# Statistics of the late token groups: from ones-matmuls on TensorE to batch statistics on VectorE

## What was changed

VectorE computes mean and variance of a late group with batch statistics, from an added float32 input, `xrow`, with tokens on the partitions. It comes in 16 loads of 512 KB a group into two buffers; each feeds two `bn_stats` of 128x512, one a tick in ticks 1 to 32, and four `bn_aggr` close them. Mean and inverse deviation are worked out on 4 columns and then written to memory and broadcast as one 128x1024 tile. The ones-matmuls, squares and the copy of the sums on ScalarE go. Key matmuls are in ticks 2 to 51, value matmuls in 59 to 105, about two in three ticks.

```diff
-SQUARES_AT = {1 + 4 * part: part for part in range(8)}
-STAT_AT = {6 + 4 * part: part for part in range(8)}
-STAT_COPY_AT, VARIANCE_AT = 35, 46
-KEY_AT = {41 + c: c for c in range(NCHUNK)}
-INVERSE_AT, SCALED_MEAN_AT, KEYS_AT = 51, 56, 72
-VALUE_AT = {77 + c: c for c in range(NCHUNK)}
+STATS_AT = {1 + i: i for i in range(32)}
+GATHER_AT = {9 + 8 * i: i for i in range(4)}
+INVERSE_AT, SCALED_MEAN_AT = 35, 37
+KEY_AT = {2 + 8 * c // 5: c for c in range(NCHUNK)}
+KEYS_AT = 54
+VALUE_AT = {59 + 3 * c // 2: c for c in range(NCHUNK)}
...
-        sq = xnT[:, 20480:22528]
-        stat4 = xnT[:, 20480:24576].bitcast(F32).rearrange("p (k h n) -> p k h n", k=2, h=2)
+        xtm = [xnT[:, 20480 + i * 2048:22528 + i * 2048].bitcast(F32) for i in range(2)]
...
-                def stat_part(g, part, xs):
-                    t.wait_ge(d_sq, 8 * (g - NEARLY) + part + 1)
-                    st = kvb
-                    for c in range(4 * part, 4 * part + 4):
-                        h = c % 2
-                        x = xs[:, (c % 8) * 512:(c % 8 + 1) * 512]
-                        t.matmul(st[32 * h:32 * h + 32, :], ones[:, 0:32], x,
-                                 start=(c < 2), stop=(c >= 30))
-                        ins = t.matmul(st[64 + 32 * h:96 + 32 * h, :], ones[:, 0:32],
-                                       sq[:, (c % 4) * 512:(c % 4 + 1) * 512],
-                                       start=(c < 2), stop=(c >= 30))
...
-                def copy_stats(g):
-                    s.wait_ge(p_st, g - NEARLY + 1)
-                    s.wait_ge(d_v, g)
-                    s.activation(kA[:], kvb, AF.Identity, bias=0.0, scale=1.0 / D).then_inc(a_st, 1)
...
+                def late_inverse_std(g):
+                    s.wait_ge(d_ga, 4 * (g - NEARLY) + 4)
+                    if g > NEARLY:
+                        s.wait_ge(c_row, 16 * (g - NEARLY))
+                    variances = mvk[:].rearrange("p (t k) -> p t k", k=2)[:, :, 1]
+                    s.activation(st8[:, 4:8], variances, AF.Ln, bias=eps_t[:], scale=1.0).then_inc(a_lnk, 1)
+                    s.wait_ge(a_lnk, g + 1)
+                    s.activation(st8[:, 4:8], st8[:, 4:8], AF.Exp, bias=0.0, scale=-0.5).then_inc(a_rsk, 1)
...
-                def squares(g, part, xs):
-                    if 8 * (g - NEARLY) + part >= 1:
-                        v.wait_ge(p_sq, 8 * (g - NEARLY) + part)
-                    x = xs[:, (part % 2) * 2048:(part % 2 + 1) * 2048]
-                    v.tensor_tensor(sq, x, x, OP.mult).then_inc(d_sq, 1)
+                def late_stats(g, i):
+                    k = 32 * (g - NEARLY) + i
+                    if i % 2 == 0:
+                        v.wait_ge(c_tm[k // 2 % 2], 16 * (k // 4 + 1))
+                    if i % 8 == 0:
+                        v.wait_ge(d_ag, 8) if k == 0 else v.wait_ge(d_ga, k // 8)
+                    v.bn_stats(stats[:, (i % 8) * 6:(i % 8 + 1) * 6],
+                               xtm[k // 2 % 2][:, (i % 2) * 512:(i % 2 + 1) * 512]).then_inc(d_bs, 1)
+
+                def gather_stats(g, tile):
+                    n = 4 * (g - NEARLY) + tile
+                    v.wait_ge(d_bs, 8 * n + 8)
+                    if g > NEARLY:
+                        v.wait_ge(d_mr, g)
+                    v.bn_aggr(mvk[:, 2 * tile:2 * tile + 2], stats[:]).then_inc(d_ga, 1)
...
+                def late_scaled_mean(g):
+                    v.wait_ge(a_rsk, g + 1)
+                    means = mvk[:].rearrange("p (t k) -> p t k", k=2)[:, :, 0]
+                    v.tensor_tensor(st8[:, 0:4], means, st8[:, 4:8], OP.mult).then_inc(d_mr, 1)
...
                 for k in range(NGROUP - NEARLY):
-                    s.wait_ge(a_st, k + 1)
-                    for r in range(4):
-                        s.dma_start(stscr[k % 2:k % 2 + 1, r * 512:(r + 1) * 512],
-                                    kA[32 * r:32 * r + 1, :]).then_inc(c_row, 16)
-                    s.wait_ge(c_row, 64 * (k + 1))
-                    s.dma_start(xnT[:, 20480:24576].bitcast(F32),
-                                stscr[k % 2:k % 2 + 1, :].partition_broadcast(128)).then_inc(c_st, 16)
+                    for n in range(16 * k, 16 * k + 16):
+                        if n >= 2:
+                            s.wait_ge(d_bs, 2 * (n - 1))
+                        s.dma_start(xtm[n % 2], xrow[n // 4][:, (n % 4) * 1024:(n % 4 + 1) * 1024]).then_inc(
+                            c_tm[n % 2], 16)
+                    s.wait_ge(d_mr, NEARLY + k + 1)
+                    with nc.allow_non_contiguous_dma(reason="1024 values of 4 bytes"):
+                        s.dma_start(stscr[k % 2].rearrange("(t p) -> p t", p=128), st8[:]).then_inc(c_row, 16)
+                    s.wait_ge(c_row, 16 * (k + 1))
+                    s.wait_ge(d_v, NEARLY + k)
+                    s.dma_start(kBC, stscr[k % 2:k % 2 + 1, :].partition_broadcast(128)).then_inc(c_st, 16)
```

More of the change, by code:

```diff
@@ L206, in build_nc @@
     xown = nc.dram_tensor("xown", [1024, D], F32, kind="ExternalInput").ap()
+    xrow = nc.dram_tensor("xrow", [32, 128, D], F32, kind="ExternalInput").ap()
     xt = nc.dram_tensor("xt", [NGROUP, 128, NCHUNK * 512], F32, kind="ExternalInput").ap()
@@ L218, in build_nc @@
     out_d = nc.dram_tensor("out", [32, 128, 1024], F32, kind="ExternalOutput").ap()
-    stscr = nc.dram_tensor("stscr", [2, 2048], F32).ap()
+    stscr = nc.dram_tensor("stscr", [2, 1024], F32).ap()
     held = contextlib.ExitStack()
@@ L242, in build_nc @@
         mvo = left(held, "mvo", [128, 16], F32)
+        mvk = left(held, "mvk", [128, 8], F32)
+        st8 = left(held, "st8", [128, 8], F32)
         negmuo = left(held, "negmuo", [128, 8], F32)
@@ L391, in build_nc @@
             c_xl = [sem(f"c_xl{i}") for i in range(NL)]
-            d_sq, p_sq, p_eq, p_vq = sem("d_sq"), sem("p_sq"), sem("p_eq"), sem("p_vq")
+            p_eq, p_vq = sem("p_eq"), sem("p_vq")
+            c_tm = [sem(f"c_tm{i}") for i in range(2)]
+            d_bs, d_ga = sem("d_bs"), sem("d_ga")
             a_sqf, d_as, d_ax, c_mask = (sem(n) for n in ("a_sqf", "d_as", "d_ax", "c_mask"))
-            d_ms, c_row, c_st = sem("d_ms"), sem("c_row"), sem("c_st")
-            p_st, a_st, p_mu, a_mu, p_ex = (sem(n) for n in ("p_st", "a_st", "p_mu", "a_mu", "p_ex"))
+            c_row, c_st = sem("c_row"), sem("c_st")
+            p_mu, a_mu, p_ex = (sem(n) for n in ("p_mu", "a_mu", "p_ex"))
             d_mm, d_var, a_lnk, a_rsk, d_mr = (sem(n) for n in ("d_mm", "d_var", "a_lnk", "a_rsk", "d_mr"))
@@ L550, in late_part @@
                         return
[L551 to L557, removed]
                     if o in KEY_AT:
@@ L561, in late_part @@
                             t.wait_ge(c_wkvl, 16)
-                            t.wait_ge(a_st, g - NEARLY + 1)
+                            t.wait_ge(a_vt, g)
                         jq = 4 * (g - NEARLY) + c // 8
+                        if c % 8 == 0:
+                            t.wait_ge(c_xl[jq % NL], 16 * (jq // NL + 1))
                         ins = t.matmul(kvb, wkv_late(c, 0), xl[jq % NL][:, (c % 8) * 512:(c % 8 + 1) * 512],
@@ L943, in late_part @@
                         return
-                    if o == STAT_COPY_AT:
-                        copy_stats(g)
                     if o == INVERSE_AT:
-                        inverse_std(g)
+                        late_inverse_std(g)
                     if o == VALUE_COPY_AT:
@@ L1073, in variance @@
                     v.tensor_tensor(kC[:], esb, kC[:], OP.subtract).then_inc(d_var, 1)
[L1075 to L1083, removed]
                 def scaled_mean(g):
@@ L1087, in scaled_mean @@
                     v.tensor_tensor(kB[:], kB[:], kC[:], OP.mult).then_inc(d_mr, 1)
+                def late_scaled_mean(g):
+                    v.wait_ge(a_rsk, g + 1)
+                    means = mvk[:].rearrange("p (t k) -> p t k", k=2)[:, :, 0]
+                    v.tensor_tensor(st8[:, 0:4], means, st8[:, 4:8], OP.mult).then_inc(d_mr, 1)
                 def keys(g):
                     v.wait_ge(p_k, g + 1)
-                    v.wait_ge(d_mr, g + 1)
+                    if g < NEARLY:
+                        v.wait_ge(d_mr, g + 1)
+                    else:
+                        v.wait_ge(c_st, 16 * (g - NEARLY + 1))
                     v.tensor_tensor(kA[:], k_bank(g), kC[:], OP.mult).then_inc(d_kr, 1)
@@ L1209, in late_part @@
                         return
[L1210 to L1216, removed]
+                    if o in GATHER_AT:
+                        gather_stats(g, GATHER_AT[o])
+                    if o in STATS_AT:
+                        late_stats(g, STATS_AT[o])
                     if o == SCALED_MEAN_AT:
-                        scaled_mean(g)
+                        late_scaled_mean(g)
                     if o == KEYS_AT:
@@ L1637, in sp @@
                 s.dma_start(diagneg, diag_in).then_inc(c_mask, 16)
+                s.wait_ge(p_q, 64)
                 for k in range(NGROUP - NEARLY):
```

(12 more changed lines are left out.)

## What the kernel has to compute

```python
def _layernorm(x, axis=-1, eps=1e-5):
    m = jnp.mean(x, axis=axis, keepdims=True)
    v = jnp.var(x, axis=axis, keepdims=True)
    return (x - m) / jnp.sqrt(v + eps)
# x: (1, 8192, 4096) float32; 32 query heads of 128, one key and one value head
q, k, v = x @ wq, x @ wk, x @ wv
probs = softmax(where(causal, q k^T / sqrt(128), -inf))
x = x + (probs v) @ wo                        # attention of layernorm(x)
x = x + base(x) + lora_out(x)                 # of layernorm(x): x @ W_base.T + b_base, top-2 of 8 experts
```

## Where the time went without the edit

| what | us |
|---|---|
| time, median of 3 runs (lowest to highest) | 2722.09 (2721.64 to 2722.11) |
| span of the profiled execution, slowest core | 2718.0 |
| span, fastest core | 2710.5 |
| TensorE busy | 2591.5 (95%) |
| VectorE busy | 1798.3 (66%) |
| ScalarE busy | 1500.1 (55%) |
| chain that ended last: TensorE, VectorE, ScalarE | 82%, 6%, 4% |
| copy of a late group's values, group 9 and group 15, starts at | 952.08 and 1725.67 |

### Its profile

One profiled execution on the slowest core, in us unless ns is written; L12 is line 12 of the kernel. 1 busy time (PEld: TensorE's weight loads), 2 busy tenths in 40 slices (PEclk: granted clock), 3 DMA queues, 4 the chain that ended last, 5 costly groups with the idle time before them and its releaser, 6 DMA issues.

```text
span 2718.0 us, 41585 instructions; the slowest of 8 cores (2710.5 to 2718.0 us)
## 1 busy us (share of the span) xinstructions
PE 2591.5 (95%) x12443; PEld 1154.5 (42%) x12647; DVE 1798.3 (66%) x2426; ACT 1500.1 (55%) x1707; POOL 177.6 (7%) x300
## 2 busy tenths in 40 slices
PE   3999999998799999999999999999999999999998
PEld 2444444443343434343444444334444444444444
DVE  6676666664888787877777777662322224877776
ACT  5443333333699999999999999991211111110110
POOL 0000000000000000000000000000000000222221
PEclk8999999999999999999999999999999999999999
DMA  9867766754221303030303020307666665688884
GB/s 279 145 113 125 131 112 119 125 110 81 62 47 32 57 23 63 17 63 17 63 17 63 17 47 17 63 1 145 159 155 145 144 147 125 105 137 128 132 121 72
DMA packets 63784, 252.84 MB, mean 93 GB/s; under 512 B 7344, under 2 KB 7472, under 8 KB 48592
## 3 DMA queue, kind: packets, MB, share of 16 engines
q0 software_dynamic: 42048, 190.66, 42.0%
q1 hardware_dynamic: 21520, 59.50, 6.6%
HBM read 390.64 MB, written 33.62 MB: 156 GB/s over the span
## 4 chain that ended last, share of the span: by engine, by line
PE 82%; DVE 6%; issue 5%; ACT 4%; DMA 2%; DVEq 0%; ACTq 0%; SPq 0%; POOL 0%; POOLq 0%
PE big L654 16%; PE big L522 15%; PE bank L618 13%; PE big L604 12%; PE big L747 9%; ACT uring L937 4%; PE bank L747 4%; PE big L501 2%; PE bank L573 2%; DMA qr<-xown 2%; PE big L499 2%; PE big L732 2%; PE bank L564 1%; DVE kwork L1143 1%; PE big L626 1%
## 5 line engine op out<-in xcount | busy, mean ns | idle before, releaser
L937 ACT ACTIVATE uring<-big,shift 128x1024 bf16<-128x1024 f32 (+1 forms) x1056 | 1085.5, 1124 | 85.2 <-PE big L604 67.5
L604 PE MATMUL big<-qr,KV 128*128 128x512 bf16 x2020 | 608.2, 380 | 24.4 <-ACT uring L937 11.2
L618 PE MATMUL bank<-uring,KV 128*128 128x512 bf16 x2047 | 598.5, 381 | 26.8 <-DVE praw L1183 23.6
L522 PE MATMUL big<-xnT,wq 128*128 128x512 bf16 x2003 | 454.8, 382 | 13.2 <-DVE xnT L1036 6.2
L654 PE MATMUL big<-qr,KV 128*128 128x512 bf16 x1792 | 391.3, 379 | 0.0
L604 PEld LDWEIGHTS big<-qr,KV 128*128 128x128 bf16 x2080 | 186.7, 98 | 317.1 <-issue 142.9
L618 PEld LDWEIGHTS bank<-uring,KV 128*128 128x128 bf16 x2080 | 201.4, 98 | 279.3 <-issue 44.1
L522 PEld LDWEIGHTS big<-xnT,wq 128*128 128x128 bf16 x2048 | 200.5, 99 | 253.1 <-issue 21.8
L1143 DVE TENSOR_TENSOR kwork<-kwork,uring 128x2048 bf16<-128x2048 bf16 x204 | 249.6, 1224 | 65.7 <-ACT uring L937 63.1
L654 PEld LDWEIGHTS big<-qr,KV 128*128 128x128 bf16 x1792 | 174.2, 98 | 204.8
L1255 DVE SCALAR_TENSOR_TENSOR xs<-big,bt,xs 128x512 f32<-128x512 f32 x64 | 48.0, 751 | 311.5 <-PE big L654 275.5
(11 more groups left out here) (220 smaller groups left out, 2725.7 us busy)
## 6 DMA issues: line engine op xcount, KB each, us to landing
wq<-wqh POOLq DMA_DIRECT2D x32, 1024.0 KB, 11.2
xnT<-xt POOLq DMA_DIRECT2D x32, 1024.0 KB, 8.3
KV<-wbh POOLq DMA_DIRECT2D x64, 512.0 KB, 8.2
KV<-woh POOLq DMA_DIRECT2D x56, 512.0 KB, 9.8
qr<-xown SPq DMA_DIRECT2D x8, 2048.0 KB, 22.1
qr<-xt POOLq DMA_DIRECT2D x16, 1024.0 KB, 9.6
xe<-xt POOLq DMA_DIRECT2D x16, 1024.0 KB, 10.0
xs<-xownt SPq DMA_DIRECT2D x64, 256.0 KB, 7.1
```

The costliest lines, as they stand in the source:

```text
L522: ins = t.matmul(qps[hid % 2], wq[ot % 2][:, c * 128:(c + 1) * 128], xnT[:, c * 1024 + hh * 512:c * 1024 + (hh + 1) * 512], start=(c == 0) ...
L604: ins = t.matmul(to, key_tile(j), qr[:, 4096 + e * 512:4096 + (e + 1) * 512], start=True, stop=j < e)
L618: ins = t.matmul(ppv, value_tile(j), u_t(b, 1, i), start=(j == 0), stop=(j == e))
L937: s.activation(u_t(b, len(tiles)), big[BUF["scores", b]][:, 0:n], AF.Exp, bias=shift[:], scale=SCALE).then_inc(a_exp, 1)
```

## Measured

New time over old: 1.079, so slower.

| | ratio to before, 95% interval | least of its runs, us |
|---|---|---|
| before | 1 | 2721.64 |
| after | 1.079 (1.0777 to 1.0803) | 2935.44 |

The changed kernel is slower by 7.9%. The kernel before was measured again beside the experiments, where its least runs were 2719.08 and 2720.43 us. The profiled execution of after has a span of 2935.5 us.

What follows compares the result with a forecast made beforehand. TensorE was taken to set the attention stage's pace, with VectorE paying in ticks 1 to 32 after the change. Relief, VectorE's work and load waits were put at +3.5 us a group, +28 over eight: 2750 us, range 2690 to 2800.

Steps and rivals of the forecast that it cites:

- TensorE's relief: Attention stage: 512 narrow matmuls, 78.4 us, leave TensorE; alone, a 117-tick group falls from 129 to about 121 us, 60 us over eight.
- VectorE's work in ticks 1 to 32: Statistics plus sums take 45 to 51 us, lag covered about four ticks; a group comes out 1 to 7 us longer.
- The rival: VectorE's lag absorbed by rings and accumulators, recovered in 85 lighter ticks; TensorE's relief counts nearly fully, 2675 us; faster: 0.26.
- The load buffers: Two buffers for 512 KB loads: about 3 us of VectorE work against an estimated 4 us load; up to 4 us a group.

## Afterwards

### Why the prediction named the right side and missed the size

Forecast were 2750 us and a range of 2690 to 2800; measured were 2937 (the ratio 1.079 on 2722), slower by 215 us. The change is slower because three costs, each larger than the gain, stand against the relief of TensorE: 45 us gained, then 96 us lost to VectorE's statistics, 76 us to waits for the loads that feed them, and 89 us to the exchange of the results through memory in pieces of 4 bytes. These were measured by taking them away: with rows of 32 bytes, no loads and narrow statistics the kernel takes 2675.3 us; with full statistics on top 2771.1; with the loads as well 2846.7; as changed 2935.4. Two steps of the prediction failed: the exchange of the results, which had no term, and the wait for the loads, whose term was half of what it measured. The first was not the only one that mattered, since 2846.7 us, the time with the exchange repaired, already lies above the range.

The sum itself did not follow from its terms. 1 to 7 us for VectorE's work and up to 4 us for the loads make 1 to 11 us a group, with 6 in the middle, which is 2770 us; the forecast took 3.5. At 11 us a group the time would have been 2810 us.

**TensorE's relief: right, a little too large.** The prediction said that without the ones-matmuls a group would fall from 129 to about 121 us, 60 us in all. Its own 1.05 us a tick give 117 x 1.05 = 122.9 us. With rows of 32 bytes, no loads and narrow statistics a group takes 122.9 us and the kernel is faster than before, by 45 us (ratio 0.9831, 0.9807 to 0.9854). TensorE had set the pace, and ScalarE could follow: the waits of its exponentials for score matmuls were 44.7 us in that kernel. The narrow statistics that it still ran, 220 ns each, are in that number, and so are the squares that VectorE no longer has and the even spread of key and value matmuls; no run told these apart from the ones-matmuls.

**VectorE's work in ticks 1 to 32: right.** Said was that statistics of 0.61 us on top of sums take 45 to 51 us for 32 ticks, that four ticks of lag at most are covered, and that a group gets 1 to 7 us longer net of the relief. With the loads left out and rows of 32 bytes a group takes 135.3 us, 5.9 more than before. Its statistics stretch (from the copy of the last group's values to the logarithm of the variance, 38 ticks) takes 52.5 us for 42.9, with VectorE busy 47.71 us of it in one group; at full width the statistics cost 12.1 us a group more in that stretch than at an eighth. The rival, that rings and accumulators absorb the lag and the kernel takes 2675 us, is refuted: narrow statistics without loads or slow stores gave 40.4 us for the stretch, full ones 52.5.

**The load buffers: mechanism right, size wrong by two.** Said was that about 3 us of VectorE's work lie between the last read of a buffer and its next need, against a load of 4 us, at most 4 us a group. The load does take 4.0 us. But with the loads the stretch goes from 52.5 to 60.9 us, 8.4 us a group, 76 us in all (2771.1 to 2846.7). The 3 us were an average over ticks, and VectorE's stream isn't even: statistics are placed one a tick, sums only where a batch completes one. When VectorE is behind, statistics of ticks without sums run back to back. The timeline of the kernel that only stores its results as rows of 32 bytes shows it:

```profile
1033.57 0.43 DVE L1163 TENSOR_TENSOR red<-kwork 128x512 bf16<-128x512 bf16 x1
1033.91 1.87 DVE L1053 BATCH_NORM_STATS2 stats<-xnT 128x6 f32<-128x512 f32 x3
1038.30 0.70 DVE L1053 BATCH_NORM_STATS2 stats<-xnT 128x6 f32<-128x512 f32 x1 [2.52 <-DMA xnT<-xrow]
...
1040.22 6.14 ACT L924 ACTIVATE uring<-big,shift 128x1024 bf16<-128x1024 f32 x6 [4.00 <-DVE kwork L1136]
```

Three statistics in 1.87 us: the first finishes a buffer, the next two use up the other, and the fourth needs the first buffer again, about 1.2 us of work after it was released, so VectorE waits 2.52 us. The sum behind it comes late, and ScalarE waits 4.00 us for a free slot of its ring.

**The exchange: the step that was left out.** The prediction put no term on the new path of the results, a store of 1024 single values of 4 bytes and a broadcast of 512 KB. From the store's issue to the keys, which wait for the broadcast, there were 27.7 us in one group of the profiled core (1233.52 to 1261.22), for 17 ticks of the schedule; with rows of 32 bytes VectorE came to the keys of the same group after 16.3 us and didn't wait. As changed, the keys waited 71.9 us in eight groups, and VectorE's later work with them. Written as 128 rows of 32 bytes, the store lands in 1.4 us, the broadcast in 4.4 us for 18.0, the wait is gone and the kernel takes 89 us less; with the loads out, the same edit brings 80.6 us (2851.7 to 2771.1). That the next loads behind the broadcast are what makes it slow was tried and is wrong: held back, they left the time at 2936.05 us. The Trainium skill, DMA: Bandwidth & Descriptors, Rules for kernel authors, says that a last dimension that isn't contiguous becomes one descriptor per element and should be rearranged. This trace agrees: 7168 packets under 512 B fewer with rows, 8 x (1024 - 128). Why the broadcast, issued after its own store has landed, is slow too is not settled, but the traces of the other cores point one way. On all eight cores of the changed kernel store and broadcast together took 21.8 to 31.1 us, and they trade against each other: in the fifth late group core 0 had 9.7 + 18.3 us, core 1 18.8 + 6.4. Where the own store lands early the broadcast is slow, where it lands late the broadcast is fast, as if both waited for the stores of all cores. No run took these apart.

**TensorE's clock: left out, and inside the three prices.** Before, the granted clock was 1.00 in both stretches of a group; after, it was 0.88 in the statistics stretch, in which TensorE had matmuls for 46.55 of 59.10 us, with stalls of several us for VectorE. The mean over a core is 0.956 where it was 0.991. TensorE's busy time rose from 2591.5 to 2623.7 us though 78.4 us of matmuls were gone. Window rows of after show a stall of 12.13 us in which TensorE, before at 1.00, fell to the lower of its two levels (1.2 of 2.4 GHz, 0.50 in the rows); the granted clock is the third number from the end:

```profile
1403.00:1407.00 4.00, 3.59 (x18) 1.59 (x17) 2.08 (x3) 3.53 (x4) 0.00 (x0) 1.00 0.20 15
1413.00:1415.00 2.00, 0.00 (x0) 0.00 (x0) 0.00 (x0) 1.19 (x2) 0.00 (x0) 0.50 0.92 133
1423.00:1425.00 2.00, 2.00 (x10) 0.92 (x10) 1.73 (x2) 2.00 (x2) 0.00 (x0) 1.00 0.00 0
```

TensorE's next matmuls came at 1420.06 us, and it had the higher level again from 1423 us on. The Trainium skill, TensorE: Matmul & The Clock Gate, HAM oscillation, describes this for a kernel whose bursts of matmuls alternate with waits, each burst beginning at half rate; the rows here agree, with 1.01 us for two matmuls in a row behind the stall and 0.59 ahead of it. How much of the 215 us is the clock was not measured by itself. An estimate from above: with all loads and the store of 4 bytes but narrow statistics TensorE was busy 2623.4 us, with rows, no loads and narrow statistics 2563.6 us, for the same 12135 matmuls. A matmul that stands alone also counts for more busy time, so the lower clock made up at most these 60 us of busy time.

### What to carry to other kernels

Price the way back of a result as carefully as its computation: list every transfer that a change adds, with its element size, and count the ticks between its issue and its first reader. For a double buffer the time that covers a transfer is the shortest stretch of work between the last read and the next need, in the order in which the engine really runs when it is late, and not the mean per tick. Where several costs overlap, take all away and put them back one at a time; taken away singly, the loads, the stores of 4 bytes and seven eighths of the statistics' width gave 84, 89 and 56 us; put back one at a time, 76, 89 and 96.

### What the runs showed of the hardware

- With all eight cores at it, a store of 1024 values of 4 bytes from 128 partitions took 8.9 to 24.3 us from its issue to the issue of the broadcast that waits for it (8 cores x 8 groups of the changed kernel), against 1.5 to 1.9 us for the same 4 KB as 128 rows of 32 bytes. The next transfer was slower as well: over all cores the 512 KB broadcast took 4.9 to 20.3 us after it, and 3.5 to 6.9 us after the row store.
- Batch statistics of 128x512 f32 last 680 ns by themselves and take 606 ns each in a sequence (38.8 us for 64); at 64 columns they last 220 ns. An eighth of the columns is a third of the time.
- Loads of 512 KB in float32, issued from SyncE, took 4.0 us (median), 3.5 us at the least and 21.7 at the most; over a statistics stretch the DMA engines' share was 0.41.
